# Last stores issued from the sync engine, shared weights split behind the first sorted tiles, words of the tile list loaded without an assert

### What is the reference?

```python
# layer 0: a FFN whose expert is picked per batch, attention, a MoE with the top 2 of 8 experts
c = down(silu(x @ W_up[e].T + b_up[e]) * (x @ W_gate[e].T + b_gate[e])) + b_down[e]   # e = argmax(cond_8[b])
h = c + gqa(rmsnorm(c, attn_norm_w), wq, wk, wv, wo)          # causal, 16 heads, 4 of keys
x = x + h + moe(rmsnorm(h, ffn_norm_w), gate_w, expert_w)     # top 2 of 8, one 256x256 matrix each
# layer 1: linear with LoRAs mixed per batch, then experts that choose their tokens, and a shared expert
hs = x @ W_base.T + b_base + 2.0 * lora(x, As, Bs, cond_8)
scores = softmax(hs @ gate_w.T).transpose(0, 2, 1)            # 16 experts
topk_w, topk_idx = top_k(scores, 32)                          # 32 tokens of 256 for each expert
eo = (gelu(xt @ Wg.T) * (xt @ Wu.T)) @ Wd.T * topk_w          # xt = hs[topk_idx]
out = scatter_add(eo) + (gelu(hs @ Ws_g.T) * (hs @ Ws_u.T)) @ Ws_d.T
return x + out
```

### Which lines change?

Four things are changed. The last store or stores of three stages go out from the sync engine, which also takes over the waits for landed stores; the last stores of the shared stage (`out`) are waited for in the experts stage, on GpSimd behind its first gathers. The constants of the shared stage are loaded from ScalarE's queue at the head of the sorted tiles, and the weights are split in eight parts of up to 128x512, one behind each of the first eight steps. The words of the tile list are read with `values_load` without the assert on their bounds. The later stages use the identity matrix that is already held, in place of three loads of it, and the lists `passed` and `passed_rows` lie in buffers of attention.

```diff
                 load_x(j, 1)
                 load_down(j, 0)
             load_down(PAIRS - 1, 1)
+            sp.wait_ge(c0_done, B)
+            sp.dma_start(c0[B - 1:B].rearrange("b p t d -> (b p) t d"), c0_sb[1][:]).then_inc(c0_last, 16)
+            for p in range(2):
+                sp.wait_ge(c0_out[p], 16 * (PAIRS - p))
+            sp.wait_ge(c0_last, 16)
 
         @block.scalar
...
                 if has_prev:
                     store(*before(j, par))
 
-            rolled(pool, lambda: None, body, lambda: store(PAIRS - 1, 1))
-            for p in range(2):
-                pool.wait_ge(c0_out[p], 16 * PAIRS)
+            rolled(pool, lambda: None, body, lambda: None)
 
         @block.vector
...
         gap_rows = routes.gap_rows
-        passed = sb("passed", [1, TILES0, EM])
-        passed_rows = sb("passed_rows", [1, TILES0, EM])
+        passed, passed_rows = (t[0:1].rearrange("p g s -> p (g s)")[:, 0:TILES0 * EM].rearrange("p (t e) -> p t e", e=EM) for t in (weights_full, weights_diag0))
...
-def sorted_tiles_phase(nc, sem, sorted_rows, results, routes, ident, ended):
+class SharedWeights:
+
+    PARTS = 8
+
...
+        self.parts = [tuple(t[:, n * 512:n * 512 + 512] for t in (self.gu_hi, self.gu_lo, gu_raw)) for n in range(4)]
+        self.parts += [tuple(t[:, n * 512:n * 512 + 512] for t in (self.dn_hi, self.dn_lo, dn_raw)) for n in range(2)]
+        self.parts += [tuple(t[:] for t in (self.a_hi, self.a_lo, self.a_raw)), rw]
+
+    def load(self, act):
+        for dst, src in self.sources:
+            act.dma_start(dst[:], src).then_inc(self.const_in, 16)
+
+    def high(self, act, s):
+        if isinstance(s[0], int) and s[1] < self.PARTS:
+            if s[1] == 0:
+                act.wait_ge(self.raw_in, 32)
+            if s[1] == self.PARTS - 2:
+                act.wait_ge(self.const_in, 16 * len(self.sources))
+            hi, _, raw = self.parts[s[1]]
+            self.nc.scalar.activation(hi, raw, ACT.Copy).then_inc(self.hi_done, 1)
+
+    def low(self, dve, s):
+        if isinstance(s[0], int) and s[1] < self.PARTS:
+            hi, lo, raw = self.parts[s[1]]
+            dve.wait_ge(self.hi_done, s[1] + 1)
+            self.nc.vector.tensor_tensor(lo, raw, hi.bitcast(F32), ALU.subtract).then_inc(self.lo_done, 1)
+
+
+ER = P
+LORA_SCALE = 2.0
+E1, H1 = 16, 512
+HT1 = H1 // P
+
+
+def sorted_tiles_phase(nc, sem, sorted_rows, results, routes, shared, ident, ended):
 
     STEPS = TILES0 // 2
+    LAST_STORES = STEPS - 2
     with ExitStack() as ctx:
         def sb(name, shape, dt=F32):
...
-                word = sp.value_load(routes.tile_rows[0:1, bass.ds(number(s, 0), 1)], min_val=0, max_val=(1 << 20) - 1)
+                word = nc.values_load(routes.tile_rows[0:1, bass.ds(number(s, 0), 1)], engines=(SP,), min_val=0, max_val=(1 << 20) - 1,
+                                      skip_runtime_bounds_check_because="the word packs two tile numbers of ten bits")
                 until(sp, turned_done, number(s, -7))
                 alone(sp)
...
+            for n in range(LAST_STORES, STEPS):
+                sp.wait_ge(kept_done, n + 1)
+                sp.dma_start(results[2 * P * n:2 * P * (n + 1), :].rearrange("(c p) d -> p c d", p=P), done_sb[n % 4][:]).then_inc(stored_last, 16)
+            for n in range(4):
+                sp.wait_ge(stored[n], 16 * ((LAST_STORES - n + 3) // 4))
+            sp.wait_ge(stored_last, 16 * (STEPS - LAST_STORES))
 
         @block.gpsimd
         def _(pool):
             def body(s):
                 n = s[1] % 4
+                if isinstance(s[0], int) and s[1] >= LAST_STORES:
+                    return
                 pool.wait_ge(kept_done, number(s, 1))
                 alone(pool)
                 pool.dma_start(results[bass.ds(2 * P * number(s, 0), 2 * P), :].rearrange("(c p) d -> p c d", p=P), done_sb[n][:]).then_inc(stored[n], 16)
 
             over_steps(pool, lambda: None, body)
-            for n in range(4):
-                pool.wait_ge(stored[n], 16 * ((STEPS - n + 3) // 4))
 
         @block.scalar
...
                 if exists(ahead(s, 2)):
                     high(ahead(s, 2))
                 keep(s)
-
+                shared.high(act, s)
+
+            shared.load(act)
             over_steps(act, first, body)
 
...
                 nc.vector.tensor_copy(routes.row_at[:], closed[(EM - 1) % 2][:]).then_inc(close_step, 1)
 
-            over_steps(dve, lambda: None, low)
+            def body(s):
+                low(s)
+                shared.low(dve, s)
+
+            over_steps(dve, lambda: None, body)
             close_rows()
...
                     at_ = 2 * s[0] + s[1] // 4
-                    words[0] = pe.value_load(routes.tile_experts[0:1, bass.ds(at_, 1)], min_val=0, max_val=(1 << 24) - 1)
+                    words[0] = nc.values_load(routes.tile_experts[0:1, bass.ds(at_, 1)], engines=(PE,), min_val=0, max_val=(1 << 24) - 1,
+                                              skip_runtime_bounds_check_because="the word packs eight expert numbers of three bits")
                 if exists(ahead(s, 2)):
...
-        CONSTS = ((a_raw, a_er), (b_raw, b_er), (rw_raw, gate_w),
-                  (wb_sb, w_base), (bb_sb, b_base), (cond_sb, cond_er), (ident, ident_in))
...
-            for dst, src in CONSTS:
-                sp.dma_start(dst[:], src).then_inc(const_in, 16)
-
             def load_sum(j, par):
                 i = 2 * j + par
...
-            rolled(sp, first, body, lambda: None)
+            def store_last_out():
+                sp.wait_ge(out_done, B)
+                sp.dma_start(out[B - 1:B].rearrange("b (t p) d -> p (b t) d", p=P), out_sb[1][:]).then_inc(out_out[2], 16)
+
+            rolled(sp, first, body, store_last_out)
+            for p in range(2):
+                sp.wait_ge(hs_out[p], 16 * PAIRS)
...
-            rolled(pool, first, body, lambda: store_out(PAIRS - 1, 1))
-            for p in range(2):
-                pool.wait_ge(hs_out[p], 16 * PAIRS)
-                pool.wait_ge(out_out[p], 16 * PAIRS)
+            rolled(pool, first, body, lambda: None)
 
...
             def first():
-                act.wait_ge(shared_in, 32)
-                act.wait_ge(const_in, 16 * len(CONSTS))
-                for dst, src in ((gu_hi, gu_raw), (dn_hi, dn_raw), (a_hi, a_raw), (rw_hi, rw_raw)):
-                    nc.scalar.activation(dst[:], src[:], ACT.Copy).then_inc(w_hi_done, 1)
                 b_high(0, 0)
...
             def first():
-                dve.wait_ge(w_hi_done, 4)
-                for dst, src, hi in ((gu_lo, gu_raw, gu_hi), (dn_lo, dn_raw, dn_hi), (a_lo, a_raw, a_hi), (rw_lo, rw_raw, rw_hi)):
-                    nc.vector.tensor_tensor(dst[:], src[:], hi[:].bitcast(F32), ALU.subtract).then_inc(w_lo_done, 1)
                 scale_b(0, 0)
                 b_low(0, 0)
...
             def first():
-                pe.wait_ge(const_in, 16 * len(CONSTS))
-                pe.wait_ge(w_lo_done, 4)
                 lora(0, 0)
                 turn_x1(0, 0)
                 cond(0, 0)
...
         def _(sp):
-            sp.dma_start(ident[:], ident_in).then_inc(const_in, 16)
             sp.dma_start(row0[:], first_row).then_inc(const_in, 16)
...
+                for n, last in enumerate((PAIRS, PAIRS - 1, 1)):
+                    pool.wait_ge(out_out[n], 16 * last)
...
+        logits = ctx.enter_context(nc.sbuf_tensor("route_logits", [P, TT, B * E1], F32))
+        slot_row = ctx.enter_context(nc.sbuf_tensor("slot_row", [P, GROUPS, CAP], U32))
+        slot_weight = ctx.enter_context(nc.sbuf_tensor("slot_weight", [P, GROUPS, CAP], F32))
+        out_out = [sem(f"sh_out_out{n}") for n in range(3)]
...
-            sorted_tiles_phase(nc, sem, sorted_rows, results, routes, at.ident, passing_later)
-        logits = ctx.enter_context(nc.sbuf_tensor("route_logits", [P, TT, B * E1], F32))
-        slot_row = ctx.enter_context(nc.sbuf_tensor("slot_row", [P, GROUPS, CAP], U32))
-        slot_weight = ctx.enter_context(nc.sbuf_tensor("slot_weight", [P, GROUPS, CAP], F32))
-        lora_shared_phase(nc, sem, sums, results, routes, x1, t["cond_er"], t["w_base"], t["b_base"], t["lora_a"], t["lora_b"], t["route_w"],
-                          shared_gu, shared_d, shared_in, t["ident"], hs, logits, t["out"])
-        topk_phase(nc, sem, logits, t["first_row"], t["ident"], slot_row, slot_weight)
+            shared = SharedWeights(nc, weights_ctx, sem, shared_gu, shared_d, shared_in, [t[n] for n in ("lora_a", "lora_b", "route_w", "w_base", "b_base", "cond_er")])
+            sorted_tiles_phase(nc, sem, sorted_rows, results, routes, shared, at.ident, passing_later)
+            lora_shared_phase(nc, sem, sums, results, routes, shared, x1, at.ident, hs, logits, t["out"], out_out)
+        topk_phase(nc, sem, logits, t["first_row"], at.ident, slot_row, slot_weight)
         experts_phase(nc, sem, hs.rearrange(rows), slot_row, slot_weight, t["expert_gu"], t["expert_d"],
```

(65 more changed lines are left out.)

### Where does the old version spend its time?

One profiled execution on the slowest core, in us unless ns is written; L12 is line 12 of the kernel. 1 busy time (PEld: TensorE's weight loads), 2 busy tenths in 40 slices (PEclk: granted clock), 3 DMA queues, 4 the chain that ended last, 5 costly groups with the idle time before them and its releaser, 6 DMA issues. The chain is left out here.

```text
span 2361.8 us, 52021 instructions
## 1 busy us (share of the span) xinstructions
PE 2124.3 (90%) x16904; PEld 1797.4 (76%) x16905; DVE 1375.8 (58%) x2784; ACT 1115.0 (47%) x2202; POOL 957.5 (41%) x1058
## 2 busy tenths in 40 slices
PE   6999968899999999995697799999929999999997
PEld 5999965566666666663686799999927888888886
DVE  5778745567666676664333677666654544544542
ACT  5676634455555555553354333333314444444453
POOL 0000001245455454455333444444315556556563
PEclk9999978899999999997899899999969999999999
DMA  6666611322122122122676444444304554454543
GB/s 229 245 238 231 247 61 35 124 74 82 58 81 78 60 82 71 67 69 86 191 243 214 127 142 153 140 142 152 124 29 103 111 112 90 110 111 89 111 85 34
DMA packets 127612, 285.08 MB, mean 121 GB/s; under 512 B 20609, under 2 KB 58882, under 8 KB 121090
## 3 DMA queue, kind: packets, MB, share of 16 engines
q1 hardware_dynamic: 77506, 173.24, 22.1%
q0 software_dynamic: 49984, 110.14, 18.6%
HBM read 187.36 MB, written 95.42 MB: 120 GB/s over the span
## 5 line engine op out<-in xcount | busy, mean ns | idle before, releaser
L898 DVE TENSOR_REDUCE neg_max<-ring 128x2 f32<-128x512 f32 (+1 forms) x384 | 251.1, 680 | 108.8 <-PE ring L1218 108.6
L744 POOL TENSOR_SCALAR_AFFINE_SELECT weights_diag<-weights_diag 128x512 f32<-128x512 f32 x256 | 156.2, 636 | 339.6 <-ACT weights_diag L815 339.2
L2335 POOL DMA_INDIRECT out<-eo,row_put x128 | 202.2, 1580 | 161.1 <-ACT eo L2398 134.9
L2473 DVE TENSOR_TENSOR ex_hid<-ex_up_ps,gelu 128x512 f32<-128x512 f32 x128 | 87.0, 689 | 174.6 <-ACT gelu L2382 167.7
L2325 POOL DMA_INDIRECT toks<-hs,row_get x128 | 135.0, 1054 | 127.2 <-DVE row_get L2439 90.3
L2382 ACT ACTIVATE gelu<-ex_gate_ps 128x512 f32<-128x512 f32 x128 | 76.3, 596 | 189.2 <-PE ex_up_ps L60 185.1
L815 ACT ACTIVATE weights_diag<-ring 128x512 f32<-128x512 f32 x256 | 138.6, 601 | 35.7 <-PE ring L1234 34.3
L1755 POOL DMA_INDIRECT picked_rows<-results,lo_row_now x128 | 132.2, 1033 | 57.3 <-issue 29.4
L752 POOL DMA_INDIRECT sorted_rows<-h_sb,row_now x128 | 129.7, 1014 | 46.5 <-issue 32.3
L58 PE MATMUL ex_down_ps<-ex_dn_lo,ex_hid_hi 128*128 128x256 f32 x512 | 143.5, 280 | 2.8 <-issue 2.8
L60 PE MATMUL ex_down_ps<-ex_dn_hi,ex_hid_hi 128*128 128x256 f32 x512 | 143.1, 280 | 0.0
(11 more groups left out here) (323 smaller groups left out, 7699.8 us busy)
## 6 DMA issues: line engine op xcount, KB each, us to landing
ug_raw<-in_w_ug SPq DMA_DIRECT2D x32, 1028.0 KB, 5.0
dn_raw<-in_w_dn SPq DMA_DIRECT2D x32, 640.0 KB, 6.3
so_rows<-sorted_rows SPq DMA_DIRECT2D x136, 128.0 KB, 2.5
results<-so_done POOLq DMA_DIRECT2D x68, 256.0 KB, 3.1
expert_gu<-in_expert_gu SPq DMA_DIRECT2D x16, 1024.0 KB
x_raw<-in_x_t SPq DMA_DIRECT2D x32, 256.0 KB, 5.1
c<-c_sb POOLq DMA_DIRECT2D x32, 256.0 KB, 5.2
c0n<-c SPq DMA_DIRECT2D x32, 256.0 KB, 3.8
```

Source lines behind the costliest of these rows:

```text
L744: nc.gpsimd.affine_select(part, part, [[0, G], [1, P]], ALU.is_ge, 0.0, base=0, channel_multiplier=-1).then_inc(kept_done, 1)
L898: nc.vector.tensor_reduce(out, src, AX_X, ALU.max, negate=True).then_inc(max_done, 1)
L2335: nc.gpsimd.indirect_dma_start(out=out_rows, out_offset=bass.IndirectOffsetOnAxis(ap=at, axis=0), in_=eo[c][:, n, :], in_offset=None, comp ...
```

### How fast was the old version?

| what | value |
|---|---|
| median of 3 runs | 2342.68 us (2338.13 to 2347.07) |
| profiled execution: its time, its span | 2363.44 us, 2361.8 us |
| mean granted TensorE clock | 0.955 |
| TensorE matmul (PE) busy | 2124.3 us, 90% |
| VectorE (DVE) busy | 1375.8 us, 58% |
| ScalarE (ACT) busy | 1115.0 us, 47% |
| GpSimd (POOL) busy | 957.5 us, 41% |

### What was expected?

TensorE is busy for 90% of the span, so gains lie where it stands still, mainly block ends: 9.5 + 1 + 4.5 + 1.5 + 2 - 1.5 = 17 us, taking 2342.7 to about 2325.5 us, between 2314 and 2337.

### Did it help?

New time over old: 0.9976, so close to no change.

| | before | changed |
|---|---|---|
| median of 20 runs | 2345.58 us (2338.13 to 2352.94) | 2339.25 us (2331.84 to 2348.58) |
| ratio to before, 95% interval | | 0.9976 [0.9965, 0.9988] |
| profiled execution: its span | 2361.8 us | 2340.4 us |
| mean granted TensorE clock in it | 0.955 | 0.954 |

The change brought 6.3 us (0.24%), not the 17 us of the forecast. The two profiled executions lie 21.4 us apart, because attention, where nothing is changed but two small buffers, took 16.4 us longer in the one of before (first squares of ScalarE at 335.4 us to first row load of the sorted tiles at 1133.5, against 332.0 to 1113.7). So the stages are compared stretch by stretch, each from its own first instruction.

A forecast was written before the change was run, and what follows sets the result against it.

The forecast's parts named there:

- The splits in the first steps: Sorted tiles: eight splits of about 0.6 us each on ScalarE and VectorE, plus competing constants' loads, cost 1.5 us.
- The strongest way to the other side: First eight tile steps each delayed 2 us, TensorE's clock held low: 20 us lost against 17, 2346 us; slower given 0.05.
- The missing asserts: Sorted tiles: 17 word loads on TensorE's queue each save some 0.15 us of assert register work, 2 us together.
- The entry of the shared stage: Sorted tiles to shared stage: first sum waits only for gathers, saving 9.5 us; sync engine's last store saves about 1 more.
- The two other block ends: Shared stage to top-k: output store no longer waited for, 4.5 us; first stage to attention: sync engine store, 1.5 us.

The follow-up runs named there:

- run 871: Not a follow-up run but a verb and a count: TensorE had run 871 matmuls in a 100 us stretch of the shared stage before the change.

### Why was the prediction too good by 11 us?

The forecast was 2325.5 us (2314 to 2337) from 2342.7, a gain of 17 us. Measured were 2339.25 us against 2345.58, a gain of 6.3 us. The main cause is a wait between engines that the change adds: in the eight unrolled steps of the sorted tiles the splits of the shared weights tie every step to the end of the one before, and that costs 24.6 us (24.4 by the ratios to before). With only VectorE's half of each split moved two steps later, and all loads and splits kept, the kernel took 2314.66 us, a ratio to before of 0.9872 [0.9856, 0.9889]. So without the wait the change gains some 30 us: the forecast missed a loss of 25 us in the first steps and, the other way, most of a gain of 12.6 us in the steps behind them (125.2 to 112.6 us), and these two in part cancel in the measured time. In what follows, "stretch" is first transpose to last product of the sorted tiles, and lengths of stretches come from one profile of each kernel.

- **The splits in the first steps, said to cost 1.5 us together with the loads: the step that failed.** The prediction priced them as 0.6 us of work on two engines with room. The room was there: with the wait gone ScalarE worked 11.9 of 14.7 us and TensorE never stood still. What it did not follow is the order. ScalarE writes a shared high half only after it has copied the product of the same step; VectorE waits for that half ahead of the low half of the next tiles; and TensorE's next product needs that one. Before, VectorE was ahead of TensorE by a step; after, each product waits for the end of the one before, and eight steps took 40.9 us in place of 16.6 (first store of results to first step of the loop). TensorE stood idle for 2 us in each, 16.0 us in all, and its granted clock in these steps was 0.71 where it had been 1.00, a mean of parts at the 1.2 and the 2.4 GHz level: the 256-column matmuls take 0.41 us in some and 0.28 us in others, and TensorE's busy time grew from 15.6 to 25.5 us for nearly the same matmuls (131 and 134). The Trainium skill, in "Perfetto Trace Analysis", section "Tensor Engine Instruction (MATMUL, LD_WEIGHTS)", says that ScalarE and VectorE take their instructions strictly in order; the trace agrees, as VectorE's next low half started at 1142.22 us right behind the shared one at 1141.61, which had waited 4.55 us, while the high half that it needs had been written by 1131.4 us.
- **The strongest way to the other side, 20 us lost and the clock held low.** The size was near the measured 24.6 us and the low clock did come, but the cause was only half right: the prediction blamed delay by the splits and loads and starved tiles, the runs show engines waiting on each other in a ring, and with the same splits and loads and no ring 1 us of it is left (stretch 136.6 us, against 135.6 with the splits out of these steps). It was set against a gain of 17 us, which was itself too small.
- **The missing asserts (the bounds checks of the loaded words), said to bring 2 us: mis-sized.** They were priced on TensorE alone, by the register work of 151 ns. On TensorE they bring 3.9 us of stretch without the added wait and 5.1 us with it. But the sync engine's 68 loads carry the same assert, and that engine feeds the rows: asserted it issued 54 steps in 115.8 us, 2.15 us each, where TensorE needs under 1.9 (60 steps in 112.6 us in the changed kernel). In the kernel without the added wait, putting back the sync engine's assert alone made the kernel 14.9 us slower (2314.66 to 2329.51 us; 12.0 by the ratios), and the stretch 13.6 us longer; TensorE's alone cost 3.0 us by the medians, which is within the noise. The queue that only issues transfers was the limit of the steady loop before, and the prediction never looked at it. In the changed kernel itself that gain is there by another way: the slow steps gave the sync engine a lead of 13 us. There TensorE's assert back alone made it 2345.22 us (0.9994 [0.9982, 1.0006]), and with the sync engine's back too nothing more was lost (2346.51 us, intervals overlapping).
- **The entry of the shared stage (last product of the tiles to first sum of picked rows), said to lose 9.5 us for the splits and 1 for the store: 12.1 us, made up otherwise.** The first sum did come to wait for the gathers alone. But with the splits put back there and the constants still early the entry was 14.4 us, against 11.5 changed and 23.6 before. The constants (loaded early, and one load of the identity matrix fewer) and the stores together were worth 9.2 us, and no run separates them; the splits were worth 2.9. So what cost 24.6 us brought 2.9, and by the timed runs not even that can be seen: with the splits put back the kernel took 2319.82 us, a ratio of 0.9877 [0.9854, 0.99], against 0.9872 with them kept early and the wait gone.
- **The two other block ends, said to bring 4.5 and 1.5 us: 5.3 and 3.3 us.** The last sum to the first reduction of top-k is 1.7 us where it was 7.0, and from the last sum of the first stage to the next load it is 3.2 us where it was 6.5. In the first stage the store itself explains little of that: it landed 2.3 us after its issue on GpSimd and 2.0 us on the sync engine. But the next stage began 5.5 us after the issue on GpSimd (327.19 to 332.67 us) and 2.5 us after the issue on the sync engine (326.60 to 329.13 us). No run moved one store back alone, so these gains are read from one trace of each kernel.
- **Small terms.** The way from the first row load to the first transpose grew from 3.0 to 4.5 us. The constants' loads run there, and the prediction had them in its 1.5 us; that they are the cause was not tested, and the same way was 3.3 us in one profile with these loads. Two of the forecast's sums were rounded down: 1310.53 less 1300.6 is 9.9 and not 9.5, and 17 loads at 0.15 us are 2.6 and not 2; 2342.7 less 17 is 2325.7. Not foreseen: inside the shared stage, first sum to last output went from 417.5 to 421.3 us.

The stretches of the changed kernel add up to 3.3 + 12.1 + 5.3 won and 10.1 + 1.5 + 3.8 lost (160.5 - 150.4 for the tiles), 5.3 us, against 6.3 us by the timed runs. One profile of each kernel stands behind the stretches. The single pieces do not add up for every kernel, since the sync engine's lead and the ring act on each other.

What stays open is the 3.8 us inside the shared stage. It is in all profiles in which this stage has the new code (419.1 to 421.4 us in those with only the tile steps edited), with GpSimd busy for 193 us where it was 177, as one of its gathers takes 1.14 us in the mean where it took 1.02. On TensorE it is no wait: at full clock and busy without a gap it ran 865 and 866 matmuls in stretches of 100 us where it had run 871 and 868. Which of the moved buffers or the changed order does it was not tried.

### What carries over to other kernels?

When work is slipped into a pipelined loop "where there is room", write down for each engine what it waits for and what stands behind that wait: an instruction that waits for the end of this step, put ahead of one that prepares the next step, turns an overlap of engines into a chain, whatever its own length. Let the engine that takes such a result take it some steps later; two were enough here, at no cost in instructions. And count the steps of the queue that only issues transfers, its register work and asserts too: if it needs more per step than the engine it feeds, it is the bound. A lead of the loads over their use that shrinks says so, as in the changed kernel with both asserts back (12.3 us at the 25th step, 5.3 at the last). A short lead alone does not: in the kernel with the wait gone it was 5 us at the end, and TensorE hardly waited for rows.

### What did the runs show of the hardware?

- A runtime check of a loaded word shows as one record of 18 ns and register work of 152 ns, 0.17 us together, but on the sync engine, where that queue sets the pace, 68 of them made the stretch 13.6 us longer, 0.20 us each. On TensorE 17 checks cost 3.9 to 5.1 us of the stretch, 0.23 to 0.30 us each, one and a half to two times the 0.15 us of the register work.
- A load of a word of the tile list into a register took 272 to 276 ns in the median on the sync engine and up to 904 ns; on TensorE's queue it took 492 ns in the median before and 300 at least. The Trainium skill, in "DMA: Bandwidth & Descriptors", section "Latency and other measured facts", gives about 600 ns as the floor of a tensor load; the sync engine's medians here are under half of it and TensorE's is below it too, so for these loads the measurement decides.
- Stores of 256 KB from the sync engine landed 2.0 to 2.4 us after their issue and from GpSimd 2.3 to 2.5 us at the three block ends. What differs is the way in and out. At the end of the first stage the issue began 0.03 us after VectorE's last sum on the sync engine and 0.30 us on GpSimd, and from landing to the next stage's first load it took 0.5 us where the sync engine had waited for the store and 3.2 us where GpSimd had. At the end of the tiles the time from landing to the next load was 0.2 to 0.4 us (last issue at 1279.62, landed 2.2 to 2.4 later, next load at 1282.26) and 1.5 us (1288.70, 2.5, 1292.68). What GpSimd does in that time the trace does not show.
